# Padding records of the edge sort name a different source row in every partition

## The chip, the cores and the metric

One core of a Trainium2 chip. The metric is the device time of one execution in microseconds; times are compared as medians of several executions.

## The reference, cut to what matters

3125 nodes with 256 features, 53125 edges (sorted by destination). A two-layer graph transformer, then three relational layers; each ends in a layer norm.

```python
def transformer_conv(x, edge_index, ...):              # twice
    src, dst = edge_index[0], edge_index[1]
    qi, kj, vj = q[dst], k[src], v[src]                # 4 heads of 64
    alpha = softmax over the edges of one dst (sum(qi * kj) / 8)
    out = segment_sum(vj * alpha, dst) + x @ ws + bs
def _rgcn_layer(h, src, dst, edge_type, edge_attr, ...): # three times
    msg = relu(h[src] * (edge_attr @ nn_w.T + nn_b))
    out = h @ root + bias + sum_r mean_r(msg by dst) @ W[r]
x = layernorm(x + two convs);  x = layernorm(x + three rgcn layers)
```

## The kernel before

**Sorting.** The kernel sorts the edges again on the chip, by blocks of 128 nodes and within them by windows of 32 nodes (`W`). For each edge a record of 36 floats (32 attributes, then source, node, key) is scattered to its sorted place in `edge_records`. Sorted place k lies in partition k mod 128 of tile k // 128. The 53125 edges fill 415 tiles of 128 and 5 places of the 416th (tile 415), so partitions 5 to 127 of tile 415 hold no edge. SyncE fills these 123 places with copies of a blank record, one row of the tile `blank` each (L833): partition p of `blank` goes to partition p + 5. `blank` is set to zero (L610), so its source column (`C_SRC`) says row 0; its node column says `NP` = 3200, past every window, and its key says `NOKEY`.

**Lists of sources.** From the records two lists are made. `src_c` holds the source of each place, tile by tile, and steers the gathers of the relational layers (`relation_gathers`, L660, 416 gathers of 128 rows of 1 KB in each of three layers). The list `edge_ends` (`lin_d`) holds node x 4096 + source of every sorted place in one line, and behind it the 128 entries of `blank_lin` (L619), whose sources are rows 0, 24, 48, and so on.

**Attention tiles.** In the attention layers a tile belongs to one window, so that each window starts a new tile. `T` = 512 tiles are provided for any division of edges into windows. The start of tile t in `edge_ends` is `start_i`, at most `E` (L1809), and its 128 entries from there on are read back (L725) and turned into `src_i`. Counting the destinations that `setup_inputs(0)` draws into windows of 32 nodes and rounding each up to whole tiles gives 477 tiles. The other 35, tiles 477 to 511, start at `E`: they read the 123 blank records and the first 5 entries of `blank_lin`. What they bring is masked (their node lies in no window).

**Attention loop.** `gather_layer` (L647) runs on GpSimd over 256 pairs of tiles: two indirect transfers a pair (L654), each of 128 rows of `kv_rows` (keys and values, 516 floats, 2064 bytes a row) to 128 partitions. There are buffers for 8 pairs (half in `gring`, half in `ht`); from the ninth pair on, GpSimd waits until TensorE has used up the pair 8 before (`s_o`, set by the products L1233). TensorE waits for a pair's transfers (`s_g`), transposes its keys (L1212), ScalarE copies them (L1430), scores are made a step later (L1245), VectorE masks them and takes the running maximum (L1958), ScalarE the exponential (L1441); three to five steps later come the transpose of the weights (L1220), the products with the values (L1233) and VectorE's sums (L1968). Once VectorE has all sums it makes `rden` (L1704, L1706), and GpSimd and VectorE divide by it (L775). Batch norm, projections and the next layer follow, each behind a wait for the last.

**Relational loop.** Gathers from `h_rows` by `src_c` (L686) into 8 pairs of buffers; VectorE multiplies them with the edges' weights (L2016) once GpSimd has seen them land (`landed`, L667).

**Start of the program.** GpSimd sets up its constants in one line of instructions; L622 counts the event `consts`, for which VectorE, TensorE and SyncE wait.

Of the kernel before, what the change touches and what calls it, by code (L numbers as in the profile page):

```python
# [22 lines left out]
P = 128  # L23
N, D = 3125, 256
# [55 lines left out]
C_SRC, C_NODE, C_KEY = ND, ND + 1, ND + 2  # L80
# [148 lines left out]
def build(nc, a, out):  # L229
    ctx = ExitStack()  # L230
    with ctx:
# [169 lines left out]
        blank = gring_flat[:, 0:REC]  # L401
# [184 lines left out]
        def gpsimd_program(g):  # L586
            def step(ins):
                return pool_n.inc(ins)
# [14 lines left out]
                        allow_small_or_imprecise_dtypes=True))  # L603
            step(g.iota(iota_seg[:, :], pattern=[[1, SEG]], base=0, channel_multiplier=0,
                        allow_small_or_imprecise_dtypes=True))
            step(g.iota(iota_t, pattern=[[1, JOBC]], base=0, channel_multiplier=0,
                        allow_small_or_imprecise_dtypes=True))
# [4 lines left out]
                        allow_small_or_imprecise_dtypes=True))  # L612
            g.wait_ge(s_pool, pool_n.n)
            step(g.affine_select(out=ident[:, :], in_=ident[:, :], compare_op=ALU.not_equal, fill=1.0,
                                 base=0, pattern=[[-1, P]], channel_multiplier=1))
            step(g.affine_select(out=before[:, :], in_=before[:, :], compare_op=ALU.is_gt, fill=0.0,
                                 base=0, pattern=[[1, EP]], channel_multiplier=-1))
            step(g.memset(blank[:, C_NODE:C_NODE + 1], float(NP)))
            step(g.iota(blank_lin, pattern=[[N // P, P]], base=NP * PACK, channel_multiplier=0,  # L619
                        allow_small_or_imprecise_dtypes=True))  # L620
            g.wait_ge(s_pool, pool_n.n)
# [1483 lines left out]
        @block.gpsimd  # L2105
        def _(g):
            gpsimd_program(g)
# [32 lines left out]
```

## Time and profile before

| | us |
|---|---|
| median of 3 runs | 3949.74 (3948.39 to 3953.41) |
| the profiled execution's own time | 3949.63 |
| its span in the trace | 3947.9 |
| TensorE busy | 3040.4 (77% of the span) |
| VectorE busy | 2875.9 (73%) |
| GpSimd busy | 2669.4 (68%) |
| ScalarE busy | 1543.8 (39%) |
| GpSimd's gathers of `kv_rows`, busy | 489.6 + 486.5 (1024 of them) |
| chain that ended last: waits for transfers | 12% of the span |

The busy shares are averages over stages with different limits: the sort (to about 430 us), tables, the first attention layer (from about 628 to 1303 us), the second (to about 2075 us), and three relational layers. No engine is busy all the time, so a change is read at its own stage. The span runs from the first to the last instruction; the execution's own time lies 1.73 us above it.

### The profile page before, as it was taken

The page shows a single profiled execution, that of the slowest core. Times are in us where ns is not written, and L with a number is a line of the kernel's source. Part 1 is how long each engine was busy: PE and PEld are TensorE (multiplying, and loading weights), DVE is VectorE, ACT ScalarE, POOL GpSimd, SP SyncE. Part 2 cuts the span into 40 slices and gives each one's busy share as a digit, 9 for nine tenths or more (in the row PEclk, how much of TensorE's full clock was granted, in tenths as well). Part 3 has the DMA queues.
Part 4 walks back from the last instruction along what each step waited for, and adds up shares of the span by engine and source line. Part 5 has one row for each costly group of instructions (what it writes and reads, how often), then busy time and mean ns, then how long its engine had stood idle before and what let it go on. Part 6 is the DMA issues. An engine that isn't in the chain of part 4 may idle for free.

```text
span 3947.9 us, 117111 instructions
## 1 busy us (share of the span) xinstructions
PE 3040.4 (77%) x29094; PEld 2276.9 (58%) x29094; DVE 2875.9 (73%) x10472; ACT 1543.8 (39%) x3818; POOL 2669.4 (68%) x2834
## 2 busy tenths in 40 slices
PE   5888106777776797777765999887998987898996
PEld 3444004555554475555543777776777766777775
DVE  9999215777776677777767777776777776788887
ACT  1000004666666246666652333332333332232322
POOL 5777765777776267777755777675777665667774
PEclk8777557999999899999996999999999999999998
DMA  2222127888888268888883444443444443344443
GB/s 73 56 56 53 31 85 234 236 237 235 238 237 204 79 188 235 236 237 235 236 180 122 121 128 124 121 124 107 123 123 121 122 121 99 113 119 118 118 117 102
DMA packets 386490, 576.46 MB, mean 146 GB/s; under 512 B 134784, under 2 KB 272435, under 8 KB 386165
## 3 DMA queue, kind: packets, MB, share of 16 engines
q0 software_dynamic: 155264, 442.19, 40.0%
q1 hardware_dynamic: 176106, 123.75, 10.8%
q10 hardware_dynamic: 54794, 6.81, 1.1%
q8 instruction: 127, 2.08, 0.2%
q14 instruction: 199, 1.62, 0.1%
HBM read 531.36 MB, written 41.07 MB: 145 GB/s over the span
## 4 chain that ended last, share of the span: by engine, by line
issue 20%; PE 19%; POOL 17%; DMA 12%; DVE 9%; DVEq 5%; ACT 1%; POOLq 1%; ACTq 1%; SPq 0%
PE bank L1320 7%; POOL gring L686 6%; POOL ht L654 5%; DMA gring<-h_rows,gidx 4%; POOL gring L654 4%; DMA ht<-kv_rows,src_i 4%; DMA gring<-kv_rows,src_i 3%; PE bank L1271 3%; PE bank L1303 2%; DVE region L2023 2%; DVE rings L2016 2%; PE bank L1212 1%; PE bank L1233 1%; DVEq L2023 1%; DVEq L2016 1%
## 5 line engine op out<-in xcount | busy, mean ns | idle before, releaser
L686 POOL DMA_INDIRECT gring<-h_rows,gidx x1248 | 1198.8, 961 | 499.9 <-issue 375.1
L1320 PE MATMUL bank<-ht,rings 128*128 128x96 f32 x6192 | 862.7, 285 | 179.0 <-DVE region L2023 169.4
L1320 PEld LDWEIGHTS bank<-ht,rings 128*128 128x128 f32 x6192 | 771.2, 195 | 361.8 <-issue 301.1
L1402 ACT ACTIVATE rings<-rings 128x512 f32<-128x512 f32 x774 | 487.4, 630 | 1206.7 <-DVE rings L2016 1163.5
L2016 DVE TENSOR_TENSOR rings<-bank,gring 128x256 f32<-128x256 f32 x1548 | 653.0, 422 | 371.7 <-POOLq L667 232.5
L654 POOL DMA_INDIRECT gring<-kv_rows,src_i x512 | 489.6, 956 | 244.2 <-issue 138.9
L654 POOL DMA_INDIRECT ht<-kv_rows,src_i x512 | 486.5, 950 | 172.3 <-issue 132.7
L2023 DVE TENSOR_TENSOR region<-region,bank 128x192 f32 x1548 | 546.5, 353 | 39.4 <-PE bank L1320 19.5
L1441 ACT ACTIVATE ht<-ht,ntop 128x129 f32<-128x129 f32 x1024 | 413.2, 404 | 313.0 <-DVE ntop L1958 307.5
L634 POOL DMA_INDIRECT edge_records<-rings x416 | 409.8, 985 | 155.0 <-issue 150.8
L1958 DVE CUSTOM_DVE_ANT_0 ht<-bank,rings,ht 128x128 f32<-128x128 f32 x1024 | 357.0, 349 | 196.3 <-PE bank L1245 93.3
L1271 PE MATMUL bank<-nnwt,rings 64*128 64x256 f32 x3096 | 459.0, 417 | 37.2 <-DMA rings<-edge_attr_T 37.2
L1271 PEld LDWEIGHTS bank<-nnwt,rings 64*128 64x128 f32 x3096 | 277.8, 193 | 134.6 <-issue 95.0
L1245 PE MATMUL bank<-rings 128*64 128x128 f32 x4096 | 349.0, 293 | 4.0 <-issue 1.7
L1968 DVE SCALAR_TENSOR_TENSOR region<-region,ht,bank 128x65 f32 x1024 | 287.2, 280 | 79.8 <-issue 17.4
L1430 ACT COPY rings<-bank 128x512 f32<-128x512 f32 x512 | 295.4, 577 | 3.8 <-PE bank L1212 3.2
L1212 PE MATMUL bank<-ident,gring 128*128 128x128 f32 x1024 | 174.7, 296 | 131.6 <-DMA gring<-kv_rows,src_i 122.0
L1212 PE MATMUL bank<-ident,ht 128*128 128x128 f32 x1024 | 172.7, 293 | 110.2 <-DMA ht<-kv_rows,src_i 108.8
L1245 PEld LDWEIGHTS bank<-rings 128*64 128x64 f32 x4096 | 222.4, 140 | 57.5 <-issue 6.4
L1303 PE MATMUL bank<-wts,region 128*128 128x256 f32 x900 | 240.6, 393 | 0.0
L1341 ACT COPY rings<-region 128x16 f32 (+1 forms) x104 | 21.2, 204 | 509.7 <-DMA edge_records<-rings 228.5
L1212 PEld LDWEIGHTS bank<-ident,gring 128*128 128x128 f32 x1024 | 112.0, 145 | 187.2 <-DMA gring<-kv_rows,src_i 131.2
(319 smaller groups left out, 4229.1 us busy)
## 6 DMA issues: line engine op xcount, KB each, us to landing
rings<-node_in_window_T SPq DMA_DIRECT2D x256, 128.0 KB
rings<-edge_attr_T SPq DMA_DIRECT2D x1548, 16.0 KB
gring<-h_rows,gidx POOLq DMA_INDIRECT x1248
kv_rows<-rows SPq DMA_DIRECT2D x50, 258.0 KB, 2.6
ht<-h_rows SPq DMA_DIRECT2D x75, 128.0 KB
gring<-kv_rows,src_i POOLq DMA_INDIRECT x512
ht<-kv_rows,src_i POOLq DMA_INDIRECT x512
region<-edge_records SPq DMA_DIRECT2D x13, 576.0 KB, 6.5
```

Source lines behind the costliest of these rows:

```text
L634: g.indirect_dma_start(out=rec_d, out_offset=bass.IndirectOffsetOnAxis(ap=stage_row[0:n, slot, c:c + 1], axis=0), in_=stage[0:n, slot, c, ...
L654: g.indirect_dma_start(out=slot_rows(t % TU), out_offset=None, in_=rows, in_offset=bass.IndirectOffsetOnAxis(ap=src_i[:, t:t + 1], axis=0) ...
L686: g.indirect_dma_start(out=gring_r[:, 2 * u + k, :], out_offset=None, in_=h_d[l], in_offset=bass.IndirectOffsetOnAxis(ap=gidx_r[:, half, 2 ...
L1212: ins = pe.transpose(bank[slot % 2][:, (2 * k + c) * P:(2 * k + c + 1) * P], kv_slot(2 * slot + k)[:, c * P:(c + 1) * P], ident[:, :])
L1245: ins = pe.matmul(bank[2 + slot % 2][c * 2 * W:(c + 1) * 2 * W, k * P:(k + 1) * P], qs[:, 2 * (slot % RL) + k, c, :], kt[:, slot % 2, k, c ...
L1271: ins = pe.matmul(bank[2 * b + k][:, pair * D:(pair + 1) * D], eat[g, e, pair, :], nnwt[g, :], start=True, stop=True)
L1320: ins = pe.matmul(b[:, (2 * k + c) * SEG:(2 * k + c + 1) * SEG], prod[:, slot % RL, (2 * k + c) * P:(2 * k + c + 1) * P], one, start=True, ...
L1402: act.activation(prod[:, slot % RL, :], prod[:, slot % RL, :], ACT.Relu).then_inc(s_msg, 1)
L1441: ins = act.activation(et[:, 2 * (slot % RL) + k, :], xs[:, 2 * (slot % 2) + k, :], ACT.Exp, bias=ntop[:, 2 * slot + k:2 * slot + k + 1], ...
L1958: v.tensor_tensor_reduce(x[:, 0:P], bank[2 + slot % 2][:, k * P:(k + 1) * P], mask[:, slot // 2 % 2, 2 * (slot % 2) + k, :], 1.0, x[:, P:P ...
L2016: return v.tensor_tensor(prod[:, p % RL, k * D:(k + 1) * D], weights, row, ALU.mult)
L2023: v.tensor_tensor(o, o, sums.rearrange("p (s d) -> p s d", d=W), ALU.add).then_inc(s_racc, 1)
```

## The change

One `iota` is added on GpSimd, between the memset of the node column and the iota of `blank_lin`. It writes 24 x p into the source column of partition p of `blank` (`N // P` is 24). The blank record of partition p then names source row 24 p instead of row 0. Nothing else is changed.

```diff
             step(g.memset(blank[:, C_NODE:C_NODE + 1], float(NP)))
+            step(g.iota(blank[:, C_SRC:C_SRC + 1], pattern=[[0, 1]], base=0, channel_multiplier=N // P,
+                        allow_small_or_imprecise_dtypes=True))
             step(g.iota(blank_lin, pattern=[[N // P, P]], base=NP * PACK, channel_multiplier=0,
                         allow_small_or_imprecise_dtypes=True))
             g.wait_ge(s_pool, pool_n.n)
```

## Rows read from the trace of the kernel before

**Rows 1.** The page's GB/s line, 40 equal slices of 98.7 us.

```profile
GB/s 73 56 56 53 31 85 234 236 237 235 238 237 204 79 188 235 236 237 235 236 180 122 121 128 124 121 124 107 123 123 121 122 121 99 113 119 118 118 117 102
```

**Rows 2.** Table by windows, end of first attention layer; busy us (count).

```profile
core 0: us, PE busy (x) PEld busy (x) DVE busy (x) ACT busy (x) POOL busy (x), PEclk, DMA share, GB/s
...
1205.00:1230.00 25.00, 20.18 (x328) 14.47 (x324) 18.76 (x100) 17.62 (x51) 18.91 (x21) 0.98 0.81 235
...
1260.00:1270.00 10.00, 5.48 (x90) 3.97 (x90) 5.81 (x30) 5.49 (x16) 5.81 (x7) 1.00 0.85 182
```

**Rows 3.** Same table, end of the second attention layer.

```profile
2043.00:2053.00 10.00, 5.43 (x90) 3.97 (x90) 5.91 (x30) 5.92 (x17) 5.90 (x7) 1.00 0.92 169
```

**Rows 4.** POOL in order of time, first attention layer: start, us, instruction.

```profile
1229.86 0.95 POOL L654 DMA_INDIRECT ht<-kv_rows,src_i  x1 [0.30 <-issue]
...
1262.81 0.94 POOL L654 DMA_INDIRECT gring<-kv_rows,src_i  x1 [1.04 <-PE bank L1233]
...
1266.06 0.95 POOL L654 DMA_INDIRECT gring<-kv_rows,src_i  x1 [1.06 <-PE bank L1233]
...
1283.71 0.95 POOL L654 DMA_INDIRECT ht<-kv_rows,src_i  x1 [0.30 <-issue]
1303.04 7.17 POOL L775 TENSOR_TENSOR region<-region,rden 128x1280 f32<-128x1280 f32 x2 [18.38 <-DVE rden L1706]
```

**Rows 5.** POOL in order of time, second attention layer.

```profile
2003.32 0.94 POOL L654 DMA_INDIRECT ht<-kv_rows,src_i  x1 [0.30 <-issue]
...
2054.53 0.94 POOL L654 DMA_INDIRECT ht<-kv_rows,src_i  x1 [0.30 <-issue]
2075.35 7.17 POOL L775 TENSOR_TENSOR region<-region,rden 128x1280 f32<-128x1280 f32 x2 [19.88 <-DVE rden L1706]
```

**Rows 6.** Gathers by tile, 660 to 1229.5 us: min/median/max ns, first, last start.

```profile
L654 POOL DMA_INDIRECT gring<-kv_rows,src_i x225: 942/946/1212, 659.4 to 1222.4; - x113
...
L654 POOL DMA_INDIRECT ht<-kv_rows,src_i x229: 942/946/1171, 660.7 to 1228.6; - x115
```

**Rows 7.** Chain that ended last, transfers only: start, us, what.

```profile
1041.28 4.64 DMA gring<-kv_rows,src_i
...
1227.36 4.76 DMA ht<-kv_rows,src_i
...
1250.74 9.96 DMA ht<-kv_rows,src_i
...
2054.53 10.96 DMA ht<-kv_rows,src_i
```

**Rows 8.** TensorE's key transposes in order of time, first attention layer.

```profile
1287.68 1.12 PE L1212 MATMUL bank<-ident,ht 128*128 128x128 f32 x4 [0.79 <-DMA ht<-kv_rows,src_i]
...
1290.80 0.84 PE L1212 MATMUL bank<-ident,ht 128*128 128x128 f32 x4
...
1292.74 0.66 PE L1212 MATMUL bank<-ident,ht 128*128 128x128 f32 x4
```

**Rows 9.** TensorE's last key transpose of the second attention layer.

```profile
2065.53 0.66 PE L1212 MATMUL bank<-ident,ht 128*128 128x128 f32 x4 [0.76 <-DMA ht<-kv_rows,src_i]
```

**Rows 10.** Transfers from 570 to 625 us: GB/s in 40 slices, issue group.

```profile
GB/s 19 1 30 188 419 422 426 419 355 285 231 354 377 372 374 395 350 395 351 406 352 414 341 415 353 404 365 385 236 0 0 175 285 286 204 302 343 276 0 0
...
region<-edge_records SPq DMA_DIRECT2D x13, 576.0 KB, 6.5
```

**Rows 11.** Chain, relation layers: a gather inside a layer, the last gather.

```profile
3563.50 2.83 DMA gring<-h_rows,gidx
...
3905.51 3.92 DMA gring<-h_rows,gidx
```

**Rows 12.** DVE in order of time, product on the last gathered rows.

```profile
3909.80 0.42 DVE L2016 TENSOR_TENSOR rings<-bank,gring 128x256 f32<-128x256 f32 x1 [1.12 <-POOLq L667]
```

**Rows 13.** POOL in order of time: the nearest iota of the setup.

```profile
3.73 0.12 POOL L608 IOTA part_i<- 128x1 int32 x1
```

**Rows 14.** DVE in order of time, its first wait.

```profile
5.83 0.15 DVE L1532 TENSOR_SCALAR part_m<-part_i 128x1 int32<-128x1 int32 x1 [5.70 <-POOL gring L622]
```

## The prediction

> **What bounds the kernel now.** I read the page's line of moved bytes first, since the change alters only addresses. It stands at 234 to 238 GB/s through both attention layers and drops to 204 and 180 in the two slices in which those layers end [rows 1]. So I asked for finer windows there. In the first layer, up to 1230 us the 16 DMA engines are busy 0.81 of the time and move 235 GB/s; from 1260 to 1270 us they are busy 0.85 and move 182, while TensorE's busy time falls from 20.18 of 25 us to 5.48 of 10, and VectorE's from 18.76 of 25 to 5.81 of 10 [rows 2]. The second layer ends alike: share 0.92, 169 GB/s [rows 3]. The transfers take longer for fewer bytes, and the engines that use the data have less to do, not more: the transfers are the bound there.
>
> Next GpSimd in order of time. Counted back from the last gather of the first layer, which starts at 1283.71, the 35th from the end starts at 1229.86 [rows 4]; that is tile 477, the first of the 35 without an edge. Ahead of it 454 gathers run from 659.4 to 1228.6 us [rows 6], a pitch of 569.2 / 453 = 1.2565 us, and GpSimd's own issue sets it (0.95 busy, 0.30 idle that nothing else explains). After it, once the eight pairs of buffers are used up, GpSimd waits for TensorE's value products, and pairs start 3.25 us apart (1262.81 to 1266.06 [rows 4]), or 1.63 us a gather. TensorE in turn waits for the rows. In the chain, ten waits for gathers of edges from 1041.28 to 1227.36 take 4.47 to 5.08 us, mean 4.79; the gathers of empty tiles take 9.96 and 10.96 [rows 7]. Before the change 124 of the 128 rows in each of these are row 0 (123 blank records and the first of `blank_lin`), and no other gather of the layer has such a list. Both layers slow down at that tile, and nothing else changes there: the loads of `node_in_window_T` go on as before. That is why I put the slow gathers down to the repeated row.
>
> **The change part by part.** *The added iota.* The nearest instruction is the iota of 128 x 1 integers, 0.12 us [rows 13]; setup instructions overlap a little, so 0.12 is the upper bound and nothing the lower. VectorE's first work waits for L622, a few instructions behind [rows 14], and runs on from there without a stop, so this is on the path; I take +0.1 us. The blank records' store waits for the same event, but GpSimd's first scatter comes tens of microseconds later, so nothing waits there.
>
> *Gathers of the first attention layer.* If a list of rows 24 p behaves like a list of edges' sources (about 125 different rows of 128), the 34 gathers behind 1229.86 keep the pitch of 1.2565: the last starts at 1229.86 + 42.72 = 1272.58, lands 4.79 later, at 1277.37, and TensorE transposes it then. Before, that transpose starts at 1292.74 [rows 8]: 15.4 us earlier. What is late next is the rest of the pipeline, from that transpose to the division: 1303.04 - 1292.74 = 10.3 us [rows 4, 8], which I leave as it is. TensorE itself can keep up: the last two pairs, both landed, are 1.94 us apart [rows 8], below the 2.51 of two gathers.
>
> *Second attention layer.* In the same way 2003.32 + 42.72 + 4.79 = 2050.83 against 2065.53 [rows 5, 9]: 14.7 us. The rest to the division is again about 9.8 us [rows 5, 9].
>
> A pair isn't always used as soon as it lands: TensorE can be behind, as at 1290.80, where no wait for a transfer stands before the transpose [rows 8]. A microsecond or so behind in half of the cases is an estimate from the 1.94 us that a pair takes it; I take off 0.6 us a layer. The two layers then give 15.4 + 14.7 - 1.2 = 28.9 us.
>
> *Last gather of each relational layer.* Tile 415 has 123 sources of 0 too, and is the last of the 416. Its wait in the chain of the last layer is 3.92 us; a gather within a layer shows 2.83 [rows 11], though others within the layers go up to that and above, so the difference of 1.1 us may be the row or not. VectorE was idle 1.12 us for it [rows 12]. Bounds 0 and 1.1 us a layer; I take 0.6, three times: 1.8 us.
>
> *Sum.* 28.9 + 1.8 - 0.1 = 30.6 us. The span goes from 3947.9 to 3917.3; with the 1.73 us around it 3919.0. The profiled execution lies 0.11 us under the median of the runs, so the median comes to 3919.1; I say 3919. The bounds: without the 0.6 us taken off and with 1.1 us a relational layer the gain is 33.3; with 2 us taken off each layer and nothing in the relational layers it is 26.
>
 The trace speaks for more than that on the other side: edges' rows start at any multiple of 16 bytes past a boundary and still move at 235 GB/s against 182 for row 0 [rows 2].
>
> **The rivals.** *Half of it.* The 35 empty tiles of a layer now all use the same 128 rows, and with a landing of 4.79 and a pitch of 1.26 us some four such gathers are under way at once, so each row is still read four times close together. If a row's repeats cost something at four and not only at hundreds, the pitch might settle halfway between 1.26 and 1.63 and the landing halfway too: about 15 us less, 3935. For it: GpSimd's pitch has little slack, as the engines' share is 0.81 already. Against it: four reads are few beside 124 a gather.
>
> *No change.* The slow ends might belong to something else in the empty tiles, or the new rows don't reach the list. Then 3949.8. Against it: both layers slow down at the very tile, with the DMA engines busier; and the list is made from the record's source column, with no other step between.
>
> *Slower.* The new rows lie at one fixed distance, 24 x 2064 = 49536 bytes (24576 in `h_rows`), where edges' rows lie anywhere. If the memory serves such a ladder worse than one row, the pitch passes 1.63 us, which is the point from which the change loses. Should it add as much over row 0 as row 0 adds over edges' rows, 0.37 us a gather, 70 gathers cost 26 us: 3976. Against it: the records are read back at a fixed distance too, 512 x 144 = 73728 bytes between partitions, by 13 transfers of 576 KB, in a stretch that moves 350 to 426 GB/s in 21 of 40 slices [rows 10]. The same page of the Trainium skill, "Latency and other measured facts", has such a case: copies with rows 512 KiB apart at 207 GB/s, 4 MiB apart at 103. At 103 GB/s a gather of 264192 bytes would take an estimated 2.6 us, and the 70 would cost some 65 us more; but the distances here are far shorter and no power of two, and no run here shows that loss.
>
> **How the numbers follow.** Full gain 0.77 (3916 to 3924 by the bounds), half 0.12, no change 0.07, slower 0.04. The likeliest gives 3919. The range starts a little below the full gain's bound, 3913, since a shift of 30 us may also move the phase of later loops by a few us, and reaches to the middle of the half case, 3935; that leaves out no more than 0.17. A measurement of this kernel can tell about 0.2%, 7.9 us, from no change: faster 0.89 (full and half), same 0.07, slower 0.04.
>
> **What would show it.** In the profile after: the slice of 204 GB/s and the one of 180 rise or, as the layers end earlier, show their idle end only; windows over the last 35 gathers show 235 GB/s at a DMA share near 0.81; GpSimd's gathers keep a pitch of 1.25 to the last; the chain has no wait of 9 to 11 us for a gather of `kv_rows`; the first layer's division starts near 1288 and the second's near 2046 (14.8 us and 28.9 us earlier). The last gathers of the relational layers land in under 3.9 us if their share is right. It is wrong if the chain still shows waits over 6 us there, or if the gathers keep their pitch and something behind them is late: then the pipeline's rest of some 10 us has grown.

## The result and the profile after

The changed kernel is faster, by more than was forecast. In the first four runs its median is 3917.23 us against 3951.57 us of the kernel before, and the ratio of the runs, after to before, is 0.9902 (95% interval 0.9875 to 0.9930). In a second comparison (below) it is 0.9893 (0.9878 to 0.9908). On the 3949.74 us that stand ahead of the forecast the first ratio makes 3911 us: a gain of 38.7 us where 30.6 us were forecast, and 2 us below the range's lower end of 3913 us. The medians of the four runs alone differ by 34.3 us. The profiled execution after spans 3902.9 us, 45.0 less than the one before; it is also the fastest of the four runs (3904.65 us; the others took 3915.62 to 3919.17), so part of its 45 us is likely to be chance.

The page's moved bytes after, in 40 slices of 97.6 us, answer to [rows 1]. The 13th slice keeps 237 GB/s (204 before), since the first layer now ends right behind it, and the 21st, in which the second layer ends, shows 211 (180 before):

```profile
GB/s 72 54 56 54 32 63 242 238 236 237 237 238 237 82 193 237 234 237 234 238 211 116 123 124 124 122 125 109 121 124 122 122 122 100 116 118 118 118 117 104
```

By windows, the end of the first attention layer after (columns as in [rows 2]):

```profile
1205.00:1230.00 25.00, 18.01 (x299) 12.86 (x297) 18.03 (x97) 17.11 (x50) 18.91 (x21) 1.00 0.83 239
...
1250.00:1260.00 10.00, 7.23 (x120) 5.29 (x120) 7.20 (x38) 6.74 (x20) 7.56 (x9) 1.00 0.82 253
1260.00:1270.00 10.00, 7.42 (x120) 5.31 (x120) 7.41 (x39) 7.12 (x21) 7.56 (x9) 1.00 0.84 230
```

The 235 GB/s hold to the last gathers, at a DMA share of 0.84, as they do among the edges' tiles; TensorE is busy 7.42 of 10 us instead of 5.48, VectorE 7.41 instead of 5.81. GpSimd in order of time shows why, for the first layer (answering to [rows 4]) and the second (to [rows 5]); the first row of each is the gather of tile 477, the second the last gather, the third the division:

```profile
1228.21 0.94 POOL L656 DMA_INDIRECT ht<-kv_rows,src_i  x1 [0.30 <-issue]
...
1270.74 0.95 POOL L656 DMA_INDIRECT ht<-kv_rows,src_i  x1 [0.30 <-issue]
1284.45 7.17 POOL L777 TENSOR_TENSOR region<-region,rden 128x1280 f32<-128x1280 f32 x2 [12.76 <-DVE rden L1708]
...
1984.01 0.95 POOL L656 DMA_INDIRECT ht<-kv_rows,src_i  x1 [0.30 <-issue]
...
2026.83 0.95 POOL L656 DMA_INDIRECT ht<-kv_rows,src_i  x1 [0.30 <-issue]
2040.86 7.17 POOL L777 TENSOR_TENSOR region<-region,rden 128x1280 f32<-128x1280 f32 x2 [13.09 <-DVE rden L1708]
```

From tile 477 to the last gather are now 42.53 and 42.82 us (53.85 and 51.21 before), a pitch of 1.25 and 1.26 us. The division starts 56.24 and 56.85 us after tile 477's gather instead of 73.18 and 72.03. The chain after has no long wait for these gathers (answering to [rows 7]):

```profile
1225.71 4.62 DMA ht<-kv_rows,src_i
...
1250.73 4.68 DMA ht<-kv_rows,src_i
1270.74 3.64 DMA ht<-kv_rows,src_i
...
2016.82 4.89 DMA gring<-kv_rows,src_i
```

TensorE's last key transposes (to [rows 8] and [rows 9]) start 3.68 us and 3.59 us after the last gathers' starts, not 9.03 and 11.00. In the first layer the transpose still waits 0.33 us for its rows; in the second no wait stands before it:

```profile
1274.42 0.66 PE L1214 MATMUL bank<-ident,ht 128*128 128x128 f32 x4 [0.33 <-DMA ht<-kv_rows,src_i]
...
2030.42 0.66 PE L1214 MATMUL bank<-ident,ht 128*128 128x128 f32 x4
```

In the relational layers, VectorE's products around the last gather of the third layer (it starts at 3861.83) wait 0.39 us for a landing, and then not at all, where [rows 12] shows 1.12 us:

```profile
3863.17 0.42 DVE L2018 TENSOR_TENSOR rings<-bank,gring 128x256 f32<-128x256 f32 x1 [0.39 <-POOLq L669]
...
3865.47 0.42 DVE L2018 TENSOR_TENSOR rings<-bank,gring 128x256 f32<-128x256 f32 x1
```

At the start, VectorE's first work comes at 5.92 instead of 5.83 us [rows 14]: the added instruction costs 0.09 us.

### The profile page after: what moved, and what is told of

Its sections match the earlier page's. It is cut to its first block, busy times and chain, and to the rows that moved or that the text cites. A ratio compares the mean times of both kernels' runs of the same rounds, so it can differ in the third digit from the quotient of the medians.

```text
span 3902.9 us, 117112 instructions
## 1 busy us (share of the span) xinstructions
PE 3018.5 (77%) x29094; PEld 2259.1 (58%) x29094; DVE 2874.1 (74%) x10472; ACT 1540.9 (39%) x3818; POOL 2667.5 (68%) x2835
## 4 chain that ended last, share of the span: by engine, by line
PE 20%; issue 19%; POOL 15%; DMA 11%; DVE 10%; DVEq 5%; ACT 2%; POOLq 1%; ACTq 1%; SPq 0%
PE bank L1322 7%; POOL gring L688 6%; POOL ht L656 5%; DMA ht<-kv_rows,src_i 4%; DMA gring<-h_rows,gidx 4%; PE bank L1273 3%; POOL gring L656 3%; PE bank L1305 2%; DVE region L2025 2%; DMA gring<-kv_rows,src_i 2%; DVE rings L2018 2%; PE bank L1235 1%; PE bank L1214 1%; DVE ht L1960 1%; DVEq L2025 1%
## 5 line engine op out<-in xcount | busy, mean ns | idle before, releaser
L1429 ACT COPY rings<-region 128x128 f32 x512 | 146.4, 286 | 187.8 <-issue 110.7
```

## The experiments

The yardstick for the attention layers is the time from the start of tile 477's gather to the division, which the trace gives for both layers of any kernel; for the relational layers it is the time from each last gather to the next layer's first one (or to the end), summed over the three. All kernels that change "attention lists only" start from the kernel before and have this edit, which lets an empty tile read the 128 entries of `blank_lin` in place of blank records:

```diff
-            tell("starts", v.tensor_scalar(start_i[:, :], start_f[:, :], float(E), None, ALU.min))
+            tell("starts", v.tensor_scalar(start_i[:, :], start_f[:, :], float(CT * P), None, ALU.min))
```

| kernel | sources of an empty tile | tile 477 to division, us (layer 1, 2) | last gathers to next layer, us | relational layers, first to last gather, us | ratio to before |
|---|---|---|---|---|---|
| before (profile) | row 0 x 124 and 4 others | 73.2, 72.0 | 93.2 | 1712.1 | 1 |
| after (profile) | rows 24 p | 56.2, 56.9 | 88.9 | 1705.9 | 0.9902 |
| again | rows 24 p | 56.6, 56.7 | 88.8 | 1716.8 | 0.9893 |
| att_only | rows 24 p | 56.5, 56.9 | 90.8 | 1715.3 | 0.9906 |
| rel_only | row 0 x 128 | 76.4, 74.1 | 89.6 | 1721.8 | 0.9992 |
| row1001 | row 1001 x 128 | 74.5, 74.6 | 91.6 | 1713.8 | 1.0005 |
| rows2 | 2 rows x 64 | 57.4, 70.2 | 92.6 | 1712.6 | 3931.0 us / 3950.9 us |
| rows2_again | the same | 58.1, 69.8 | 92.6 | 1713.6 | 3934.1 us / 3948.8 us |
| rows4 | 4 rows x 32 | 57.7, 56.7 | 91.8 | 1708.8 | 3916.6 us / 3937.5 us |
| rows16 | 16 rows x 8, in turn | 56.3, 56.8 | 91.0 | 1708.6 | 3911.7 us / 3937.5 us |
| rows16_blocks | 16 rows x 8, in blocks | 56.2, 57.4 | 92.3 | 1702.7 | 3907.0 us / 3937.5 us |
| neighbours | rows 0 to 127 | 56.9, 56.8 | 92.4 | 1717.4 | 3923.6 us / 3937.5 us |
| share96 | row 0 x 96, 32 others | 65.9, 62.8 | 90.9 | 1705.4 | 3927.0 us / 3950.9 us |
| share64 | row 0 x 64, 64 others | 56.3, 57.5 | 92.5 | 1714.0 | 3917.2 us / 3950.9 us |

Where the last column has two times, they are one execution each of the kernel and of the kernel before on the same chip. The kernel before took from 3937.5 to 3965.1 us over all its executions, so for those only the stretches of the trace are compared.

**The change once more, for its size.** No edit.

> The changed kernel once more, for the size of the gain and for how far its parts repeat. First theory: the repeated row costs 16.9 us at the end of the first attention layer and 15.2 us at that of the second (both read from the two profiles), and about 1.4 us at the end of each relational layer, 36 us in all; what the first profile shows beyond that (45 us) is difference from run to run. Then the median of the ratio is near 0.991 and the three relational layers, from the first store of h_rows to the end, take between 1800 and 1811 us. Second theory: the relational layers gain some 10 us for good; then they take 1801 again and the ratio is 0.989 or less. The forecast's sum (30.6 us) would give 0.9923.

The ratio is 0.9893 (0.9878 to 0.9908), 3916.35 us against 3960.17. The two ends repeat within 0.4 us. The relational layers do not: from their first to their last gather they take 1716.8 us here and took 1705.9 in the other execution of this kernel. The second theory falls: those 6.2 us between the first two profiles are chance, as the table's spread for this stretch shows. But the first theory's 36 us was short too.

**Attention lists alone.** The edit above, nothing else.

> Only the attention layers' lists are changed: the records still name row 0, but the start of an empty tile is held at the first entry of blank_lin, whose 128 sources are rows 24 p; tile 415 of the relational layers keeps its 123 zeros. First theory: 32 us faster (0.9919), last gathers of the relational layers landing after 3.9 us as before. Second theory: as fast or faster than that by attention alone, 34 us, and 10 us slower than the changed kernel. If another thing in the change than the list of sources made it faster, this kernel is as slow as the one before.

Ratio 0.9906 (0.9891 to 0.9921), 3920.39 us against 3960.17: most of the gain, by the list alone. The ends are those of the changed kernel; here is the first layer's (tile 477's gather, the last one, the division):

```profile
1229.04 0.95 POOL L654 DMA_INDIRECT ht<-kv_rows,src_i  x1 [0.30 <-issue]
...
1271.59 0.94 POOL L654 DMA_INDIRECT ht<-kv_rows,src_i  x1 [0.30 <-issue]
1285.53 7.17 POOL L775 TENSOR_TENSOR region<-region,rden 128x1280 f32<-128x1280 f32 x2 [13.00 <-DVE rden L1706]
```

**Relational lists alone.** The changed kernel with that edit, and `blank_lin` naming row 0 throughout.

```diff
-            step(g.iota(blank_lin, pattern=[[N // P, P]], base=NP * PACK, channel_multiplier=0,
+            step(g.iota(blank_lin, pattern=[[0, P]], base=NP * PACK, channel_multiplier=0,
```

> Only the relational layers' lists are changed: records name row 24 p, but all 35 empty tiles of a layer read 128 entries that name row 0. First theory: 4 us faster than before (0.9990), with the three last gathers landing in about 3 us; the gathers of empty tiles 1.6 us apart, their landing 10 us. Second theory: 10 us faster (0.9975). The forecast said 1.8 us (0.9995).

Ratio 0.9992 (0.9983 to 1.0001): 3 us, with an interval that just touches none. The chain (start, us, what) has the long waits again in both layers:

```profile
1256.88 10.53 DMA ht<-kv_rows,src_i
...
1284.54 10.08 DMA ht<-kv_rows,src_i
...
2043.82 10.22 DMA gring<-kv_rows,src_i
2057.58 11.65 DMA ht<-kv_rows,src_i
```

Tile 477's gather and the last one lie 55.36 and 52.60 us apart in the two layers:

```profile
1229.18 0.95 POOL L656 DMA_INDIRECT ht<-kv_rows,src_i  x1 [0.30 <-issue]
...
1284.54 0.95 POOL L656 DMA_INDIRECT ht<-kv_rows,src_i  x1 [0.30 <-issue]
...
2004.98 0.95 POOL L656 DMA_INDIRECT ht<-kv_rows,src_i  x1 [0.30 <-issue]
...
2057.58 0.94 POOL L656 DMA_INDIRECT ht<-kv_rows,src_i  x1 [0.30 <-issue]
```

The time from the last gathers to what follows them, 89.6 us in the table, is that of the changed kernel. Over all kernels it is 88.8 to 89.6 us in the three without the zeros in tile 415 (mean 89.1) and 90.8 to 93.2 in the eleven with them (mean 92.0): 2.9 us for the three layers.

**Another single row.** The edit above, and `base=NP * PACK + 1001` with `pattern=[[0, P]]` for `blank_lin`.

> Only the attention lists: all 128 sources of an empty tile name row 1001 in place of row 0. If the repetition is what costs, the ends of the layers are as slow as before: gathers 1.5 to 1.7 us apart, waits of 9 to 11 us, time within 0.2% of before. If it is row 0 itself (its place at the head of the table, or its alignment), gathers are 1.25 us apart and the time is some 32 us less.

Ratio 1.0005 (0.9994 to 1.0016), ends of 74.5 and 74.6 us. So it is the repetition, not row 0 or its place. In the second layer the last gather starts 55.45 us after tile 477's (GpSimd in order of time: these two and the division):

```profile
2001.69 0.95 POOL L654 DMA_INDIRECT ht<-kv_rows,src_i  x1 [0.30 <-issue]
...
2057.14 0.94 POOL L654 DMA_INDIRECT ht<-kv_rows,src_i  x1 [0.30 <-issue]
2076.26 7.17 POOL L775 TENSOR_TENSOR region<-region,rden 128x1280 f32<-128x1280 f32 x2 [18.17 <-DVE rden L1706]
```

**How many different rows are needed.** The edit above, with `blank_lin` as 4 or 16 rows in turn, as 16 rows in blocks of eight partitions, and as 128 neighbours.

```diff
-            step(g.iota(blank_lin, pattern=[[N // P, P]], ...
+            step(g.iota(blank_lin.rearrange("o (m k) -> o m k", k=4), pattern=[[0, P // 4], [N // 4, 4]], ...    # rows4
+            step(g.iota(blank_lin.rearrange("o (m k) -> o m k", k=16), pattern=[[0, P // 16], [N // 16, 16]], ... # rows16
+            step(g.iota(blank_lin.rearrange("o (m k) -> o m k", k=8), pattern=[[N // 16, 16], [0, 8]], ...        # rows16_blocks
+            step(g.iota(blank_lin, pattern=[[1, P]], ...                                                          # neighbours
```

> Attention lists only: an empty tile's 128 sources name 4 different rows (0, 781, 1562, 2343), in turn over the partitions, each 32 times. Theory of repetition by degrees: from tile 477 to the division takes between the 74 us of one row and the 56.6 us of 128 rows, nearer the former. If only a single shared row costs, it is already 57 us.

> The same with 16 different rows, 195 apart, each 8 times. Repetition by degrees: 57 to 62 us from tile 477 to the division, since GpSimd's pitch of 1.25 us hides what is left. If each repeat costs its share however often, 127 to 112 repeats of 128, it is still over 70 us.

> The same 16 rows, but eight neighbouring partitions share one. If only the number of different rows counts, as the run with the rows in turn; if what costs is that descriptors next to each other ask for the same bytes, slower than that run, towards 74 us.

> Attention lists only: partition p names row p, 128 different rows that lie one behind the other. If different rows are all that is needed, 56.6 us from tile 477 to the division as with rows 24 p. If the distance of 24 rows matters (for or against), the two differ by more than 1 us an end.

Four rows are as good as 128 but for 1.2 us in one end, and neither the order of 16 rows nor the distance between 128 matters by more than 0.7 us an end. Degrees by the number of repeats fall. The rows of rows4, first layer (tile 477, last gather, division):

```profile
1231.92 0.94 POOL L654 DMA_INDIRECT ht<-kv_rows,src_i  x1 [0.30 <-issue]
...
1274.64 0.94 POOL L654 DMA_INDIRECT ht<-kv_rows,src_i  x1 [0.30 <-issue]
1289.60 7.17 POOL L775 TENSOR_TENSOR region<-region,rden 128x1280 f32<-128x1280 f32 x2 [14.01 <-DVE rden L1706]
```

**Where a single row stops serving.** The edit above; `blank_lin` as 2 rows in turn, and as row 0 for the first 96 or 64 entries.

```diff
+            step(g.iota(blank_lin.rearrange("o (m k) -> o m k", k=2), pattern=[[0, P // 2], [N // 2, 2]], ...     # rows2
+            step(g.iota(blank_lin[:, 0:96], pattern=[[0, 96]], base=NP * PACK, ...                                # share96 (share64: 64)
+            step(g.iota(blank_lin[:, 96:P], pattern=[[N // P, P - 96]], base=NP * PACK + 96 * (N // P), ...
```

> Attention lists only: 2 different rows, in turn over the partitions, each 64 times. In the stretches with one row the gathers moved 163 GB/s (7.01 MB in 43 us, kernel before) and 147 GB/s (6.34 MB in 43 us, row 1001), where GpSimd's pitch asks for 264192 bytes in 1.25 us, 211 GB/s. Theory of a ceiling of some 155 GB/s on one row: two rows, 106 GB/s each, are below it, and tile 477 to the division takes 57 us. Theory of degrees (more than 32 repeats cost): 60 to 70 us.

> Attention lists only: 96 of the 128 partitions name row 0, the other 32 a row each. Ceiling: 96 of 128 of 211 GB/s is 158 GB/s, just at it, so 57 to 62 us from tile 477 to the division. Theory of repeats: 96 repeats cost three quarters of what 124 do, about 70 us.

> Attention lists only: 64 partitions name row 0, the other 64 a row each. Ceiling: 106 GB/s from row 0, so 57 us, as with two rows. Theory of repeats: 64 repeats cost half, about 65 us.

> The run with two rows once more. There the first layer's end took 57.4 us and the second's 70.2. If rows 0 and 1562 of the second table lie so that they hinder each other and those of the first do not, the same comes out again: 57 and 70 us. If two rows are just at the edge of what is served and chance decides, the two ends come out otherwise, anywhere from 57 to 70 us.

Half the reads on one row cost nothing (56.3 and 57.5 us), three quarters cost 65.9 and 62.8. The ceiling theory had half free and three quarters just at the edge, at most 62 us; the first layer misses that. As 64 repeats of row 0 cost nothing, the theory that every repeat costs its share falls. In share96, from 1245 to 1275 us, the DMA engines are busy nearly throughout and move 203 GB/s (first line; the second is the gathers' queue: packets, MB, share of 16 engines):

```profile
1245.00:1275.00 30.00, 21.94 (x328) 16.07 (x330) 18.77 (x98) 18.69 (x53) 19.01 (x20) 0.89 0.96 203
...
q0 software_dynamic: 1655, 5.46, 89.6%
```

That is 182 GB/s for the gathers, and three quarters of it, 137 GB/s, come from row 0: less than the 147 GB/s that row 1001 gave when all 128 reads named it. So a fixed ceiling of 155 GB/s on a row is too simple. What holds is that 106 GB/s asked of row 0 is served without loss and 158 GB/s is not.

Two rows are the miss: nearly free in the first layer, 70 us in the second, and the same in the repeat (58.1 and 69.8). The chain of the repeat, second layer:

```profile
2009.22 8.99 DMA ht<-kv_rows,src_i
...
2025.71 7.89 DMA gring<-kv_rows,src_i
2036.96 10.43 DMA ht<-kv_rows,src_i
```

So it is not chance: rows 0 and 1562 of the second table are served nearly as slowly as one row, the same rows of the first table are not. The ceiling is then not one of a row by itself. What the two rows share was not tried.

## Why the forecast came out short

**The mechanism held.** The ends of both attention layers were bound by transfers of one repeated row; with other rows GpSimd's issue sets the pace to the last gather, and the pipeline's rest follows. The gathers' spacing came as worked out: 42.53 and 42.82 us from tile 477 to the last gather, 42.72 forecast. The added iota cost 0.09 us, 0.1 forecast.

**The step that failed is the size of the terms**, three of them too small a gain and one too large:

- *The landing of the last gather.* The sum took 4.79 us, the mean of gathers with others behind them. The last ones have nothing behind them, and TensorE uses their rows 3.68 and 3.59 us after they start (3.64 us in the chain). That is 2.3 us for both layers, the largest miss.
- *The 0.6 us taken off each layer* for TensorE being behind was not needed: both last transposes come earlier than the landing alone was put at. 1.2 us.
- *The relational layers' last gathers* are worth 2.9 us, not 1.8. The bounds of 0 and 1.1 us a layer held 0.97; I chose too near the middle.
- *The rest of the pipeline*, from the last transpose to the division, was left at 10.3 and 9.8 us. It took 10.0 and 10.4 us, 0.3 us the other way.

Together these make 34.9 us: 32.1 at the ends, as the first pair of profiles shows them, and 2.9 - 0.1. That is 0.9912 of 3949.7, within the first interval and just outside the second; the forecast's 30.6 us is 0.9923, within the first and further outside the second. The full gain's bound, 33.3 us, kept the landing at 4.79 us; with 3.64 it would have been 35.6. The range's lower end, 3913, allowed 37 us, but for "the phase of later loops", which no run shows.

**What stays open** is the other 3.8 us of the 38.7. One candidate is that the slow ends are known from a single profile of the kernel before (73.2 and 72.0 us). The two kernels with one row in all 128 places show 74.1 to 76.4 us; with the mean of all three profiles the ends gain 35.0 us and the whole 37.8, or 0.9904, inside both intervals. But their lists are not the same: the kernel before repeats row 0 in 124 places. From tile 477 to the last gather rel_only takes 1.5 and 1.4 us more than the kernel before, where 4 more reads in 124 make an estimated 1.7 us, if the 53.85 us go with the reads of that row; row1001 takes 0.4 and 4.2 us more. So the longer ends may come in part from the list, and how much of them is chance is not settled. The one slow end that was profiled twice with the same list, the second layer of rows2, repeats within 0.4 us.

**Of the first pair's 45.0 us**, 32.1 lie at the ends and 4.3 after the relational layers' last gathers. The rest is not shown to be the change: 6.2 between the relational layers' first and last gathers (a stretch that takes 1702.7 to 1721.8 us over the fourteen profiles, without order by kernel), and 2.4 elsewhere.

**The rivals.** *Half of it* fell: it had each row read once in each of four gathers under way; with four rows each is read 32 times in every gather, and the ends are at 57.7 and 56.7 us. *No change* fell with the traces above. *Slower* by a fixed distance fell: rows 24 apart and neighbours differ by no more than 0.7 us. The Trainium skill, "DMA: Bandwidth & Descriptors", "Latency and other measured facts", tells of copies that slow down as the distance of their rows grows through large powers of two, from 207 GB/s at 512 KiB to 103 at 4 MiB. At 49536 bytes the windows show no loss (253 and 230 GB/s in the last two full ones), and no run here tried the page's distances. But the pair of rows in the second table shows that with very few rows their places matter too: 57.4 us in the first table, 70.2 in the second.

## What to carry to other kernels

Padding that is gathered should name different rows, even where its values are thrown away: a list of indices that repeats one row can make transfers the bound of a stretch that something else bounds elsewhere. A slice in which the share of the DMA engines stays and the bytes fall shows it: here 0.81 and 235 GB/s among the edges' tiles, 0.85 and 182 among the empty ones. When a sum is made, the landing of a last transfer should be taken from one that has nothing behind it: 3.64 us here, where the others took 4.79. And the difference of two single profiles is partly chance: the relational layers' gathers took 1702.7 to 1721.8 us in fourteen profiles, whatever the kernel.

## What the runs showed of the hardware

Gathers that all name one row are served more slowly than GpSimd asks for them. Two stretches of the kernel before, by DMA queue (packets, MB, share of 16 engines): among edges' tiles, 1186 to 1229 us,

```profile
q0 software_dynamic: 2778, 9.20, 73.3%
```

and among empty ones, 1240 to 1283 us:

```profile
q0 software_dynamic: 2121, 7.01, 80.5%
```

The packets' time is 0.733 x 16 x 43 / 2778 = 0.18 us each in the first and 0.805 x 16 x 43 / 2121 = 0.26 us in the second, and the gathers fall from 214 to 163 GB/s. With row 1001 it is 147 GB/s. Half of the 211 GB/s that GpSimd asks for, taken from row 0, is served without loss; three quarters is not. What limits it was not tried, nor why two rows help in one table and not in the other.
